# An opening written out engine by engine, and a row bias added by accumulating transfers

## The edit

Each engine gets an `opening()` that lists the operations of the first steps one by one; `step` takes over at s = 11 (at 4 for the load queue). `up` of sample 1 uses unsplit operands as sample 0 does, so no high or low parts of x tiles 8 to 15 or of w1 of sample 1 are made. For tiles 0 to 7 GpSimd still adds b2; from tile 8 on a transfer issued by GpSimd adds the b2 rows to two tiles of xrow at a time, from SBUF to SBUF, and VectorE waits on its semaphore. The loads are reordered.

```diff
-    BIAS_ROWS = 3
+    BIAS_ROWS = 4
+    PLAIN_UP, PLAIN_DOWN = 2 * PER, PER
+    OPEN = 11
+    POOL_BIAS = 8
...
 # load queue
+            def opening():
+                load_w1(0)
+                load_first_cols(2)
+                load_first_cols(3)
+                load_w2(0)
+                load_b1(0)
+                load_rows(0)
+                load_b2(0)
+                load_cols(4)
+                load_rows(2)
+                load_cols(6)
+                load_rows(4)
+                load_w(0)
+                load_gamma_beta(0)
+                load_w1(1)
+                load_cols(8)
+                load_rows(6)
+                load_cols(10)
+                load_b1(1)
+                load_w2(1)
+                load_b2(1)
+                load_cols(12)
+                load_cols(14)
+                load_rows(8)
+                load_b(0)
+                load_gamma_beta(1)
+                load_w1(2)
...
 # VectorE, add_rows
-                dve.wait_ge(rowbias_done, i + 1)
+                if i < POOL_BIAS:
+                    dve.wait_ge(rowbias_done, i + 1)
+                else:
+                    pair, slots = i // 2, XR // 2
+                    dve.wait_ge(biased[pair % slots], 16 * (pair // slots))
...
 # GpSimd
+            def bias_pair(i):
+                m = i // PER
+                pool.wait_ge(rows_in[i // 2 % (XR // 2)], 16 * (i // XR + 1))
+                if i % PER == 0:
+                    pool.wait_ge(b2_in[m % 2], 16 * (m // 2 + 1))
+                nc.gpsimd.dma_start(xrow[:, i % XR:i % XR + 2, :],
+                                    b2_rows[:, m % 2, :].unsqueeze(1).to_broadcast([P, 2, D]),
+                                    accum_op=ALU.add).then_inc(biased[i // 2 % (XR // 2)], 16)
...
+            def opening():
+                for i in range(6):
+                    bias_rows(i)
+                w_diagonal(0)
+                w_low(0, 0)
+                bias_rows(6)
+                w_low(0, 1)
+                bias_rows(7)
+                w_low(0, 2)
+                w_low(0, 3)
+                h_low(2)
+                w2_low(1)
+                bias_pair(8)
+                w1_low(2)
+                x_lo(16)
+                bias_pair(10)
+                w_diagonal(1)
+                w_low(1, 0)
+                h_low(3)
+                bias_pair(12)
+                x_lo(17)
+                bias_pair(14)
...
             def step(s):
-                if there(s + BIAS_ROWS):
-                    bias_rows(s + BIAS_ROWS)
+                if there(s + BIAS_ROWS) and (s + BIAS_ROWS) % 2 == 0:
+                    bias_pair(s + BIAS_ROWS)
...
 # TensorE, up
-                if i < PER:
-                    terms = [(w1[:, 0, k], xT[:, i % XC, :])]
+                if i < PLAIN_UP:
+                    terms = [(w1[:, m, k], xT[:, i % XC, :])]
...
+            def opening():
+                for i in range(BLOCK):
+                    up(i)
+                down(0)
+                down(1)
+                up(4)
+                up(5)
+                down(2)
+                down(3)
+                up(6)
+                up(7)
+                down(4)
+                down(5)
+                up(8)
+                down(6)
+                up(9)
+                turn(0)
+                turn(1)
+                up(10)
+                up(11)
+                down(7)
+                turn(2)
+                turn(3)
+                up(12)
+                out(0)
+                up(13)
+                down(8)
+                out(1)
+                turn(4)
+                turn(5)
+                up(14)
+                down(9)
+                out(2)
+                turn(6)
+                turn(7)
+                up(15)
+                out(3)
+                down(10)
```

More of the change, by code:

```diff
@@ L45, in cond_resid_kernel @@
     FINISH = -8
-    FIRST, LAST = -XHI, TILES - 1 - FINISH
+    LAST = TILES - 1 - FINISH
+    PLAIN_UP, PLAIN_DOWN = 2 * PER, PER
+    OPEN = 11
+    POOL_BIAS = 8
     WARM_UPS = 20
@@ L119, in cond_resid_kernel @@
         rows_in = [sem(f"rows_in{k}") for k in range(XR // 2)]
+        biased = [sem(f"biased{k}") for k in range(XR // 2)]
         stored = [sem(f"stored{k}") for k in range(OS)]
@@ L177, in load_w1 @@
                 row = l0_row(m, D)
[L178 to L181, removed]
+                if 2 <= m < 4:
+                    sp.wait_ge(up_done, PER * (m - 1))
+                if m >= 4:
+                    sp.wait_ge(w1lo_done, m - 3)
                 sp.dma_start(w1[:, m % 2], w1_all[ds(row, D), :].rearrange("(k p) a -> p k a", p=P)).then_inc(w1_in[m % 2], 16)
@@ L204, in load_b2 @@
                 if m >= 2:
-                    sp.wait_ge(rowbias_done, PER * (m - 1))
+                    sp.wait_ge(y_done, PER * (m - 1))
                 sp.dma_start(b2_rows[:, m % 2, :], b2_all[ds(row, 1), :].to_broadcast([P, D])
@@ L264, in step @@
             def step(s):
-                if s >= 0 and s % 2 == 0 and there(s + LOAD_COLS):
+                if s % 2 == 0 and XC <= s + LOAD_COLS < TILES:
                     load_cols(s + LOAD_COLS)
-                if (s + 12) % PER == 0 and 2 <= (s + 12) // PER < SAMPLES:
+                if (s + 12) % PER == 0 and 3 <= (s + 12) // PER < SAMPLES:
                     load_w1((s + 12) // PER)
-                if (s + 9) % PER == 0 and 1 <= (s + 9) // PER < SAMPLES:
+                if (s + 9) % PER == 0 and 2 <= (s + 9) // PER < SAMPLES:
@@ L270, in step @@
                     load_w2((s + 9) // PER)
                     load_b1((s + 9) // PER)
-                if (s + 8) % PER == 0 and 1 <= (s + 8) // PER < SAMPLES:
+                if (s + 8) % PER == 0 and 2 <= (s + 8) // PER < SAMPLES:
                     load_b2((s + 8) // PER)
-                if (s + 3) % PER == 0 and 1 <= (s + 3) // PER < SAMPLES:
+                if (s + 3) % PER == 0 and 2 <= (s + 3) // PER < SAMPLES:
                     load_gamma_beta((s + 3) // PER)
-                if s >= 0 and s % 2 == 0 and there(s + LOAD_ROWS):
+                if s % 2 == 0 and there(s + LOAD_ROWS):
@@ L279, in step @@
                     load_w((s + 1) // PER)
-                if s % PER == 2 and there(s):
+                if s % PER == 2 and PER <= s < TILES:
                     load_b(s // PER)
@@ L283, in step @@
                     store(s + FINISH)
-            for s in range(0, LAST + 1):
+            opening()
+            for s in range(4, LAST + 1):
                 step(s)
@@ L294, in x_hi @@
                 wait_cols(act, i)
-                if i >= PER + KC:
+                if i >= PLAIN_UP + KC:
                     act.wait_ge(up_done, i - KC + 1)
@@ L300, in w1_high @@
                 act.wait_ge(w1_in[m % 2], 16 * (m // 2 + 1))
-                if m >= 3:
+                if m >= 4:
                     act.wait_ge(up_done, PER * (m - 1))
@@ L363, in finish @@
                                      bias=b[:, i // PER, i % KC:i % KC + 1]).then_inc(final_done, 1)
+            def opening():
+                for k in range(2):
+                    nc.scalar.dma_start(xT[:, k, :], x_cols[k * P:(k + 1) * P, 0:NB]).then_inc(first_cols_in[k], 16)
+                nc.scalar.dma_start(ids0[:], l0_ids).then_inc(ids0_in, 16)
+                nc.scalar.dma_start(ids1[:], l1_ids).then_inc(ids1_in, 16)
+                act.wait_ge(eps_done, 1)
+                nc.scalar.activation(table[:], eps[:], ACT.Sqrt)
+                relu(0)
+                standard(0)
+                standard(1)
+                normalise(0)
+                standard(2)
+                relu(1)
+                normalise(1)
+                standard(3)
+                w_high(0, 0)
+                normalise(2)
+                normalise(3)
+                w_high(0, 1)
+                standard(4)
+                w_high(0, 2)
+                standard(5)
+                w_high(0, 3)
+                normalise(4)
+                x1_high(0)
+                x1_high(1)
+                relu(2)
+                h_high(2)
+                x1_high(2)
+                x1_high(3)
+                normalise(5)
+                standard(6)
+                w2_high(1)
+                standard(7)
+                normalise(6)
+                normalise(7)
+                finish(0)
+                standard(8)
+                w1_high(2)
+                x_hi(16)
+                x1_high(4)
+                x1_high(5)
+                normalise(8)
+                finish(1)
+                x_hi(17)
+                w_high(1, 0)
+                standard(9)
+                x1_high(6)
+                x1_high(7)
+                relu(3)
+                h_high(3)
+                finish(2)
+                normalise(9)
+                standard(10)
             def step(s):
@@ L371, in step @@
                     relu((s + UP) // BLOCK)
-                if PER <= s + XHI < TILES:
+                if there(s + XHI):
                     x_hi(s + XHI)
```

(133 more changed lines are left out.)

## The computation

```python
w1, w2 = W1[language_ids], W2[language_ids]          # 512x128 and 128x512 per sample
h = relu(einsum('bsh,bha->bsa', x, w1) + b1[ids])
adapted = einsum('bsa,bah->bsh', h, w2) + b2[ids]
z = x + adapted
normed = (z - mean(z)) * rsqrt(var(z) + 1e-5)        # over the last axis
x = x + normed * gamma[ids] + beta[ids]
x = x + einsum('bsd,bdh->bsh', x, W[cat_ids]) + b[cat_ids]
```

## The kernel as it stood

| | before |
|---|---|
| time, median of 3 | 325.72 us (325.53 to 325.93) |
| profiled execution | 325.84 us, span 324.1 us |
| TensorE matmul busy | 306.3 us, 95% |
| VectorE / ScalarE / GpSimd busy | 228.6 / 216.9 / 236.8 us |
| b2 additions on GpSimd | 64, 82.5 us |
| low parts of x on GpSimd | 56, 72.5 us |
| transfers | 65.39 MB, mean 202 GB/s |

### Profiler output for the unedited kernel

One profiled execution on the slowest core, in us unless ns is written; L12 is line 12 of the kernel. 1 busy time (PEld: TensorE's weight loads), 2 busy tenths in 40 slices (PEclk: granted clock), 3 DMA queues, 4 the chain that ended last, 5 costly groups with the idle time before them and its releaser, 6 DMA issues.

```text
span 324.1 us, 4841 instructions
## 1 busy us (share of the span) xinstructions
PE 306.3 (95%) x1432; PEld 247.6 (76%) x1432; DVE 228.6 (71%) x641; ACT 216.9 (67%) x390; POOL 236.8 (73%) x194
## 2 busy tenths in 40 slices
PE   8848569999999999999999999999999999999995
PEld 7315348888888888888888888888888888888884
DVE  0085945969688786969698786969597787979620
ACT  1056735878769686878669685878679684867541
POOL 0289996599987999599977999599968997451000
PEclk9995959999999999999999999999999999999999
DMA  6999545687787688686876678686985553112122
GB/s 207 298 380 366 165 146 192 194 209 192 225 272 181 209 218 317 195 226 187 267 244 164 206 253 283 190 227 209 276 234 149 208 210 115 54 54 83 74 97 97
DMA packets 40895, 65.39 MB, mean 202 GB/s; under 512 B 6052, under 2 KB 10148, under 8 KB 40868
## 3 DMA queue, kind: packets, MB, share of 16 engines
q1 hardware_dynamic: 40432, 64.29, 64.6%
q10 hardware_dynamic: 436, 0.79, 0.8%
HBM read 48.29 MB, written 16.78 MB: 201 GB/s over the span
## 4 chain that ended last, share of the span: by engine, by line
PE 84%; POOL 8%; DMA 3%; SPq 2%; DVE 1%; issue 1%; ACT 0%
PE out_ps L576 54%; PE down_ps L576 12%; PE h_ps L576 11%; PE turn_ps L629 8%; POOL xrow L515 3%; DMA xrow<-x_rows 3%; POOL xT_lo L520 2%; POOL w_lo L547 2%; SPq L159 1%; DVE turn_ps L452 0%; SPq L235 0%; DVE x1T_lo L459 0%; POOL w_lo L535 0%; POOL w_lo L530 0%; POOL hT_lo L525 0%
## 5 line engine op out<-in xcount | busy, mean ns | idle before, releaser
L576 PE MATMUL out_ps<-x1T_hi,w_hi 128*128 128x512 f32 x256 | 101.0, 395 | 2.7 <-POOL w_lo L547 2.7
L576 PE MATMUL out_ps<-x1T_hi,w_lo 128*128 128x512 f32 x256 | 100.6, 393 | 0.0
L576 PE MATMUL out_ps<-x1T_lo,w_hi 128*128 128x512 f32 x256 | 100.5, 393 | 0.0
L515 POOL TENSOR_TENSOR xrow<-xrow,b_rows 128x512 f32<-128x512 f32 x64 | 82.5, 1290 | 14.1 <-DMA b_rows<-b_all 13.1
L520 POOL TENSOR_TENSOR xT_lo<-xT,xT_hi 128x512 fp32r<-128x512 f32 x56 | 72.5, 1294 | 1.8 <-ACT xT_hi L297 1.8
L353 ACT ACTIVATE x1T_hi<-turn_ps,gamma_beta 128x512 fp32r<-128x512 f32 x64 | 43.2, 690 | 42.8 <-DVE turn_ps L452 42.8
L452 DVE SCALAR_TENSOR_TENSOR turn_ps<-turn_ps,gamma_beta,xT 128x512 f32<-128x512 f32 x64 | 45.4, 754 | 34.0 <-PE turn_ps L629 32.4
L344 ACT ACTIVATE y<-y,shift,rstd 128x512 f32<-128x512 f32 x64 | 52.6, 821 | 23.1 <-DVE shift L443 22.8
L408 DVE TENSOR_TENSOR y<-down_ps,xrow 128x512 f32<-128x512 f32 x64 | 43.8, 685 | 26.9 <-POOL xrow L515 15.3
L576 PEld LDWEIGHTS out_ps<-x1T_hi,w_hi 128*128 128x128 f32 x256 | 48.6, 190 | 13.5 <-POOL w_lo L547 3.2
L362 ACT ACTIVATE out_sb<-out_ps,b 128x512 f32<-128x512 f32 x64 | 43.8, 684 | 19.2 <-PE out_ps L576 19.2
(11 more groups left out here) (40 smaller groups left out, 360.1 us busy)
## 6 DMA issues: line engine op xcount, KB each, us to landing
xrow<-x_rows SPq DMA_DIRECT2D x32, 512.0 KB, 6.6
out_cols<-out_sb SPq DMA_DIRECT2D x64, 256.0 KB, 2.7
xT<-x_cols SPq DMA_DIRECT2D x30, 512.0 KB, 5.9
w<-w_all SPq DMA_DIRECT2D x8, 1024.0 KB, 6.1
w<-w_all SPq DMA_DIRECT2D x16, 256.0 KB, 5.0
b_rows<-b_all SPq DMA_DIRECT2D x8, 256.0 KB, 7.5
xT<-x_cols ACTq DMA_DIRECT2D x3, 256.0 KB, 3.6
xT<-x_cols SPq DMA_DIRECT2D x1, 256.0 KB, 5.5
```

Source lines behind the costliest of these rows:

```text
L515: nc.gpsimd.tensor_tensor(xrow[:, i % XR, :], xrow[:, i % XR, :], b2_rows[:, m % 2, :], ALU.add).then_inc(rowbias_done, 1)
L576: mm = nc.tensor.matmul(out, lhsT, rhs, start=first and n == 0, stop=last and n == len(terms) - 1)
```

## A guess before measuring

TensorE bounds the kernel, starved in the opening by GpSimd's list; out(0) 8 to 9 us earlier plus some shorter slow clock stretch, with little cost from unsplit products and transfers, gives about 9 us: 316.5 us, range 311.5 to 321.5.

## On the chip

New time over old: 0.9888, so faster.

The kernel now takes 322.11 us (median of 4 runs, 321.12 to 322.6) against 325.62 us before: ratio 0.9888, 95% interval 0.986 to 0.9915. That is 3.5 us faster, where about 9 us had been forecast and 321.5 us was the slow end of the range. The profiled execution has a span of 320.7 us against 324.1 us.

The account below looks back on a forecast made before the run.

Parts of the forecast that it names:

- the forecast of 9 us: Whole kernel: out(0) released 8 to 9 us earlier, plus some shortening of the slow clock stretch; gain about 9 us.
- the end moves with the moment when TensorE saturates: Whole kernel: TensorE hardly idles from the first output product on, so an earlier saturation moves the end.
- the opening was bound by GpSimd's list, and out(0) would start at 35 to 36 us: Opening: GpSimd's late last w_lo held out(0) until 44.00 us; with less on GpSimd, it starts 8 to 9 us earlier.
- the chain that had been named as the next limit: Opening, VectorE and ScalarE: rows, statistics, turn, merge and x1T_lo, about 2.4 us a tile, release out(0) next.
- GpSimd's thirteen operations: Opening: what stays ahead of and with the last w_lo, 1.23 us pitch, from b2's landing at about 14.5 to near 31 us.
- some of the slow stretch after 44 us would shorten: TensorE after 44 us: part of the slow clock stretch, 0.63 us a matmul instead of 0.39, should shorten; no separate size.
- unsplit products cost little, because they fill waits: Up of sample 1: about 0.86 us against 0.70 for three split, 1.3 us for eight, mostly filling TensorE's waits.
- the transfers fit into the queues, with four tiles of lead: Steady stretch: 28 transfers of 512 KB add 61 GB/s to 233 at share 0.78; the queues reached 348 before.
- the premise: Steady stretch: the transfers fit if accumulating costs little more than copying.
- four tiles of lead, also in the opening: Accumulating transfers: four tiles of lead named for the steady stretch's fit; no separate landing time given for the opening.
- the strongest danger was saturated queues in the steady stretch, at about 332 us: Accumulating takes several times a copy's engine time, TensorE waits some 0.3 us a tile or more; chance of slower 0.12.

## Looking back

### Why the forecast of 9 us met a gain of 3.5 us

The main cause: the first accumulating transfer, the one that adds b2 to the rows of tiles 8 and 9, landed too late, and VectorE stood 9.62 us in front of it with other work behind. TensorE then stood idle for 5.52 us, and lost some 2.6 us more at the lower clock after it. With these two tiles' b2 added by GpSimd in the same place, all else unchanged, the kernel took 314.4 us against 322.11. That is 10.6 us below the kernel before as measured beside it (325.02 us), so without this wait the forecast of 9 us would have been a little too small.

- **That the end moves with the moment when TensorE saturates.** Right. The lead over the kernel before, read from the starts of the same transposes on TensorE, was 3.38 us at turn(8), the first of tiles 8 to 11, and 3.38 us at turn(62), near the end.
- **That the opening was bound by GpSimd's list, and out(0) would start at 35 to 36 us.** Right, and a little pessimistic: it started at 34.01 us instead of 44.00, held for 1.81 us by the last x1T_lo of VectorE, the chain that had been named as the next limit. GpSimd's thirteen operations ended at 30.37 us, near the 31 us forecast, partly by luck: b2 landed early enough for them to start at 11.54 us and not at 14.5, and then they waited some 2.6 us in all for loads and for ScalarE. Nor were the transfers needed for the early start: with all the additions on GpSimd, those beyond tile 7 listed behind the low parts of w of sample 0, out(0) started at 33.49 us.
- **That some of the slow stretch after 44 us would shorten.** Right for that stretch: the twelve matmuls of out(0), the first output product, took 2.80 us (34.01 to 36.81) and no longer 5.11 (44.00 to 49.11). But another slow stretch came with the wait, as told below.
- **That unsplit products cost little, because they fill waits.** Nothing contradicts it; no run undid it alone. Nor was the new order tried without the unsplit products, so how the opening's gain divides between the two and the new order of loads stays open.
- **That the transfers fit into the queues, with four tiles of lead.** In the steady stretch this held, though the premise did not. Accumulating took more engine time than copying: by the profile's page, 14.68 MB of accumulating transfers took 25.5% of the engines' span and 64.55 MB of the load and store queue 60.8%, which by division is 5.6 us per MB against 3.0. The share of the queues rose from 0.78 to 1.03, the median store took 4.9 us instead of 2.7 to land, and yet TensorE was busy for 80.00 of 80 us. With all additions on GpSimd the kernel took 315.41 us, and with only those of tiles 8 and 9 back there 314.4 us (313.51 to 316.73): no difference clear of the noise.
- **The step that failed: four tiles of lead, also in the opening.** The forecast let four tiles of lead cover a transfer's landing. The lead was read from the loop, where a transfer is issued four tiles ahead of its addition, and the sum then carried the gain at out(0) to the end. The written list puts the first transfer behind the low part of w2 of sample 1, which itself waited 3.61 us for ScalarE. It was issued at 36.83 us, when VectorE was ready 0.3 us later, and its landing was not in the sum at all. It took 9.88 us, with 356 GB/s in the queues from 26 to 44 us, and moved no packet in the first 3.7 us of them. GpSimd's own additions for the pair took 2.53 us in the run that had them in the same place. The Trainium skill (DMA: Bandwidth & Descriptors, "Anatomy of one DMA — SWDGE (gpsimd) path") gives a transfer issued from GpSimd a fixed 2.0 us and its bytes at 436 GB/s; as an estimate by that section of the Trainium skill, 512 KB is 3.2 us. The trace does not agree for these accumulating transfers: the shortest of the 28 took 5.2 us, the median 7.7, and the measurement decides.
- **What the late landing stopped.** Each engine's operations started in the order of its written list. On VectorE add_rows(8), which waits for the transfer, stood ahead of merge(4) and merge(5), which add x to transposes of tiles 4 to 7. On ScalarE the square root for tile 8 stood ahead of the high parts that follow these merges. So merges that were ready at about 42 us started at 48.34 us, and TensorE's next transposes of the same tiles (turn(6)), which need the space that they free, at 51.98 us instead of about 46.5 us, when the work before them ended.
- **The clock after the wait.** From turn(6) to the end of out(3), the last output product of the first four tiles, TensorE needed 7.14 us (51.98 to 59.12 us); with the first transfer issued 4.9 us earlier, after a wait of only 1.55 us, the same work took 4.54 us (48.05 to 52.59 us). The granted clock was 0.57 from 50 to 58 us in the first case and 1.00 from 49 to 61 us in the second. The difference is the 2.6 us.
- **That the strongest danger was saturated queues in the steady stretch, at about 332 us.** It did not come; what cost the gain was one transfer's latency, not the transfers' throughput.

Issuing that transfer 4.9 us earlier gave only part back: 318.83 us. It then took 10.9 us until the addition that waits for it, and a later transfer, for tiles 12 and 13, held TensorE for 2.36 us. So the late issue and the long landing both belong to the cause. The earlier issue had brought back 6.5 us of lead at turn(8) (9.91 against 3.38 us) and kept 3.75 us of it to the end (7.13 against 3.38). How the loss divides between the two stays open: no run issued this transfer in the same place with quiet queues.

### What to carry to other kernels

When an operation becomes a transfer, its throughput belongs to the steady stretch and its latency to the opening: look for the first place where it is used, what stands ahead of its issue, and how many microseconds lie between the issue and the instruction that waits. If that is less than the landing time with full queues, let an engine do the first ones. And a wait in an engine's list costs all that stands behind it, so it may pay to put work that is ready ahead of an operation that waits for a transfer; no run here tried that.

### What the runs showed of the hardware that was not expected

- An accumulating transfer of 512 KB from SBUF to SBUF landed 5.3 us after its issue with quiet queues, 9.88 us when it was issued into queues that moved 356 GB/s, and 12.0 us at the most. Its packets took about 1.8 times the engine time per byte of the other transfers (5.6 against 3.0 us per MB, worked out above from the shares on the profile's page). That is not the crowding alone: in the run with tiles 8 and 9 on GpSimd, from 45 to 47 us, they were alone in the queues, and 0.24 MB took 70.0% of 2 us, again about 5.8 us per MB.
- Queues at a share of 1.03 for 80 us did not make TensorE wait once, although nearly every landing was longer. The Trainium skill (DMA: Bandwidth & Descriptors, "SWDGE vs HWDGE vs iDMA") says that each DMA engine takes turns between the queues that feed it. That fits with stores that land later and are not shut out (4.9 us against 2.7), but no run here shows the turns themselves.
- TensorE's granted clock stayed at 1.00 after idle times of 1.55 and 2.36 us, and was 0.57 over the 8 us that hold the end of one of 5.52 us. That sets no bound between them: in the kernel before, it was 0.50 from 44.00 to 48.5 us, behind an idle time of 2.73 us.
